# The softmax sum of a cross-attention: transposes on TensorE, or an all-reduce over the partitions on GpSimd

### Which function is being tuned?

```python
x = x + cross_attention(layernorm(x), ctx_1024, ...)   # the change is in here
x = x + self_attention(layernorm(x), ...)
x = x + quantised_ffn(layernorm(x), ...)

# cross_attention: B = 8 batches, 64 queries, 1601 keys of width 512, 16 heads of 64
scores = einsum('bhqd,bhkd->bhqk', q * SCALE, k)
attn = softmax(scores, axis=-1)
out = einsum('bhqk,bkhd->bqhd', attn, v) @ w_out + b_out
```

### Which lines change?

The sum over the partitions is no longer made by four transposes, a reduction, a reciprocal of 4 columns, a copy, four transposes and a copy by ScalarE. GpSimd sums acc over the partitions into all of rec by partition_all_reduce, behind its work of the next stage of scores, and VectorE inverts the 512 columns of rec in place, behind the eleventh p_lo of the following stage.

```diff
-    def a_rec(act, u):
-        act.wait_ge(s_db, u + 1)
-        act.activation(rec[:, :], banks[SUM_COLS][:, :], ACT.Copy).then_inc(s_rec, 1)
...
-    def v_den(dve, u, first=False):
-        dve.wait_ge(s_dt, u + 1)
-        dve.tensor_reduce(col[:, 2, :], banks[SUM_ROWS][:, :].rearrange("p (j n) -> p j n", j=4), AX.X,
-                          ALU.add).then_inc(s_dcol, 1)
-        dve.wait_ge(s_dcol, u + 1)
-        dve.reciprocal(col[:, 3, :], col[:, 2, :]).then_inc(s_drec, 1)
-        dve.wait_ge(s_drec, u + 1)
-        if not first:
-            dve.wait_ge(s_o, C * u)
-        dve.tensor_copy(rec[:, :].rearrange("p (j n) -> p j n", j=4),
-                        col[:, 3, :].unsqueeze(2).to_broadcast([P, 4, P])).then_inc(s_drep, 1)
+    def v_den(dve, u):
+        dve.wait_ge(s_total, u + 1)
+        dve.reciprocal(rec[:, :], rec[:, :]).then_inc(s_rec, 1)
...
+    def g_total_ready(pool, u, first=False):
+        pool.wait_ge(s_sum, (KT - 1) * (u + 1))
+        if not first:
+            pool.wait_ge(s_o, C * u)
+
+    def g_total(pool):
+        pool.partition_all_reduce(rec[:, :], acc[:, :], P, bass.bass_isa.ReduceOp.add).then_inc(s_total, 1)
...
-    def t_den_rows(pe, u, last=False):
-        pe.wait_ge(s_sum, (KT - 1) * (u + 1))
-        pe.wait_ge(s_out, KT * (u + 1 if last else u + 2))
-        for j in range(4):
-            ins = pe.transpose(banks[SUM_ROWS][:, j * P:(j + 1) * P], acc[:, j * P:(j + 1) * P], ident[:, :])
-        ins.then_inc(s_dt, 1)
-
-    def t_den_cols(pe, u):
-        pe.wait_ge(s_drep, u + 1)
-        for j in range(4):
-            ins = pe.transpose(banks[SUM_COLS][:, j * P:(j + 1) * P], rec[:, j * P:(j + 1) * P], ident[:, :])
-        ins.then_inc(s_db, 1)
...
         for k in range(KT):
             t_pv(pe, b, half, k, first, last)
-            if k == 0:
-                if not last:
-                    t_max_rows(pe, u + 1)
-                t_den_rows(pe, u, last)
+            if k == 0 and not last:
+                t_max_rows(pe, u + 1)
             if k == 1 and not last:
                 t_max_cols(pe, u + 1)
-            if k == 4:
-                t_den_cols(pe, u)
...
@@ dve_pv
-        v_den(dve, u, first)
         for k in range(3):
             v_sub(dve, v, vh, k)
...
             v_plo(dve, v, vh, k)
+            if k == KT - 3:
+                v_den(dve, u)
...
     def pool_s(pool, b, half):
         if half:
             for k in range(KT):
+                if k == KT - 1:
+                    g_total_ready(pool, 2 * b)
                 g_nat(pool, b, k)
                 if k == 3:
                     g_store(pool, b - 1, half)
         else:
             g_store(pool, b - 1, half)
             for i in range(C, QP):
+                if i == QP - 1:
+                    g_total_ready(pool, 2 * b - 1)
                 g_aq(pool, b, i)
+        g_total(pool)
```

More of the change, by code:

```diff
@@ L154, in build @@
                 ("ostage", [P, C, HALF], F32),
-                ("col", [P, 4, 4], F32),
+                ("col", [P, 4], F32),
                 ("stats", [P, RT, 6], F32), ("mv", [P, RT, 2], F32),
@@ L427, in attention @@
     absorbed_dram, sums_dram = dram["absorbed"], dram["sums"]
-    MAX_ROWS, MAX_COLS, SUM_ROWS, SUM_COLS, OUT = 1, 3, 2, 0, 4
+    MAX_ROWS, MAX_COLS, OUT = 1, 3, 4
     s_rawt, s_nat = M["s_rawt"], M["s_nat"]
@@ L438, in attention @@
     s_sum = sem("sum_step")
-    s_dt, s_dcol, s_drec, s_drep = sem("sum_transposed"), sem("sum_column"), sem("sum_inverted"), sem("sum_repeated")
-    s_db, s_rec = sem("sum_broadcast"), sem("inverse_copied")
+    s_total, s_rec = sem("sum_over_keys"), sem("inverse_ready")
     s_nhi, s_nlo = sem("nat_hi_ready"), sem("nat_lo_ready")
@@ L548, in v_mcol @@
         dve.wait_ge(s_mt, u + 1)
-        dve.tensor_reduce(col[:, 0, :], banks[bank][:, :].rearrange("p (j n) -> p j n", j=4), AX.X, ALU.max).then_inc(s_mcol, 1)
+        dve.tensor_reduce(col[:, :], banks[bank][:, :].rearrange("p (j n) -> p j n", j=4), AX.X, ALU.max).then_inc(s_mcol, 1)
         dve.wait_ge(s_mcol, u + 1)
         dve.tensor_copy(mx[:, :].rearrange("p (j n) -> p j n", j=4),
-                        col[:, 0, :].unsqueeze(2).to_broadcast([P, 4, P])).then_inc(s_mrep, 1)
+                        col[:, :].unsqueeze(2).to_broadcast([P, 4, P])).then_inc(s_mrep, 1)
     def v_sub(dve, u, half, k):
@@ L592, in g_sum @@
             if not first:
-                pool.wait_ge(s_dt, u)
+                pool.wait_ge(s_total, u)
             before = scores[:, half, 0, :]
@@ L682, in t_scores @@
             pe.wait_ge(s_aq_lo, QP * (b - 1) + C * (half + 1))
-            pe.wait_ge(s_rec, u - 1)
             pe.wait_ge(s_mcol, u)
-            pe.wait_ge(s_dcol, u - 1)
         if k >= 3 or not first or half:
@@ L754, in pe_s, with act_pv @@
             t_scores(pe, b, half, k)
-    def act_pv(act, b, half, first=False, last=False, next_s=True, w=None):
+    def act_pv(act, b, half, first=False, next_s=True, w=None):
         u, v, vh = 2 * b + half, 2 * b + half + 1, 1 - half
@@ L766, in act_pv @@
             a_aq(act, b + 1, 1)
-        if last:
-            a_rec(act, u)
-            return
         a_exp(act, v, vh, 0)
@@ L777, in act_pv @@
                 a_aq(act, b + 1, 2 + k // 2)
-            if k == 5:
-                a_rec(act, u)
             if next_s and KT - 4 <= k < KT - 1:
@@ L931, in pool_begin @@
                 g_nat(pool, 0, k - 3)
+        g_total_ready(pool, 0, first=True)
+        g_total(pool)
     def pe_begin(pe):
@@ L1128, in cross_pe @@
     def cross_pe(pe):
-        pe.wait_ge(s_rec, UNITS)
-        pe.wait_ge(s_dcol, UNITS)
+        pe.wait_ge(s_mcol, UNITS)
+        pe.wait_ge(s_sub, KT * UNITS)
         for n in range(N):
@@ L1193, in _ @@
             act_pv(act, NB - 1, 0, next_s=False, w="quantise")
-            act_pv(act, NB - 1, 1, last=True)
             cross_act_wv(act)
@@ L1241, in _ @@
             g_store(pool, NB - 1, 0)
+            g_total_ready(pool, UNITS - 1)
+            g_total(pool)
             g_store(pool, NB - 1, 1)
```

### What does the profiler show before the change?

The page is one execution under the profiler, slowest core; times in us unless marked ns, Lnnn a source line. Parts: engine busy times, 40 slices in busy tenths (PEclk is TensorE's granted clock), DMA queues, the critical chain, the costliest instruction groups (busy, mean ns, idle before and its releaser), DMA issues. The chain is left out here.

```text
span 1510.0 us, 21040 instructions
## 1 busy us (share of the span) xinstructions
PE 1383.9 (92%) x6306; PEld 1095.1 (73%) x6306; DVE 992.8 (66%) x1373; ACT 714.3 (47%) x1216; POOL 644.0 (43%) x491
## 2 busy tenths in 40 slices
PE   4979799999999999999989999999999998887258
PEld 3667578888888888888878878887888786665133
DVE  5545975756666665666547676667667675695976
ACT  3434654554455445544544355435543533462545
POOL 2411962554346434634454347334723441242510
PEclk9989999999999999999999999999999998998559
DMA  5863324251435244333423353325233526785000
GB/s 180 254 194 98 106 74 138 91 167 54 134 108 154 73 121 132 111 111 98 147 79 104 98 161 100 111 97 174 80 111 109 169 77 205 259 254 135 0 1 28
DMA packets 117568, 184.83 MB, mean 122 GB/s; under 512 B 11512, under 2 KB 48888, under 8 KB 117504
## 3 DMA queue, kind: packets, MB, share of 16 engines
q1 hardware_dynamic: 109312, 163.65, 34.7%
q0 software_dynamic: 7040, 19.40, 5.3%
q10 hardware_dynamic: 1152, 1.05, 0.2%
HBM read 149.99 MB, written 36.70 MB: 124 GB/s over the span
## 5 line engine op out<-in xcount | busy, mean ns | idle before, releaser
L82 PE MATMUL psum<-aq_hi,ct_hi 128*128 128x512 f32 (+1 forms) x832 | 328.6, 395 | 18.4 <-DVE ct_lo L530 18.4
L82 PE MATMUL psum<-p_hi,nat_hi 128*128 128x512 f32 (+1 forms) x832 | 331.5, 398 | 5.8 <-DVE ostage L583 5.8
L83 PE MATMUL psum<-aq_lo,ct_hi 128*128 128x512 f32 (+1 forms) x832 | 327.0, 393 | 0.0
L84 PE MATMUL psum<-p_hi,nat_lo 128*128 128x512 f32 (+1 forms) x832 | 326.9, 393 | 0.0
L83 PE MATMUL psum<-p_lo,nat_hi 128*128 128x512 f32 (+1 forms) x832 | 326.7, 393 | 0.0
L84 PE MATMUL psum<-aq_hi,ct_lo 128*128 128x512 f32 (+1 forms) x832 | 326.3, 392 | 0.0
L598 POOL TENSOR_TENSOR acc<-scores,acc 128x512 f32<-128x512 f32 (+1 forms) x176 | 275.2, 1564 | 87.5 <-ACT scores L500 78.3
L545 DVE TENSOR_TENSOR mx<-scores,mx 128x512 f32<-128x512 f32 (+1 forms) x176 | 139.1, 790 | 189.4 <-ACT scores L495 189.4
L495 ACT ACTIVATE scores<-psum 128x512 f32<-128x512 f32 (+1 forms) x208 | 124.4, 598 | 287.0 <-PE psum L84 286.9
L564 DVE TENSOR_TENSOR p_lo<-scores,p_hi 128x512 fp32r<-128x512 f32 (+1 forms) x208 | 179.7, 867 | 103.4 <-ACT p_hi L507 56.6
L500 ACT ACTIVATE scores<-scores 128x512 f32<-128x512 f32 (+1 forms) x208 | 129.5, 630 | 198.4 <-DVE scores L557 198.0
(11 more groups left out here) (189 smaller groups left out, 1395.7 us busy)
## 6 DMA issues: line engine op xcount, KB each, us to landing
rawt<-in_ctx_t SPq DMA_DIRECT2D x208, 256.0 KB, 2.8
nat_raw<-in_ctx SPq DMA_DIRECT2D x96, 256.0 KB, 2.8
ctx_sums<-ostage POOLq DMA_DIRECT2D x16, 1024.0 KB, 7.6
aq_raw<-in_L_ffn_w SPq DMA_DIRECT2D x64, 256.0 KB, 3.0
sums_raw<-ctx_sums SPq DMA_DIRECT2D x32, 512.0 KB, 5.5
absorbed_q<-stage SPq DMA_DIRECT2D x32, 448.0 KB, 4.5
aq_raw<-absorbed_q SPq DMA_DIRECT2D x56, 256.0 KB, 3.5
w_quantised<-w_out SPq DMA_DIRECT2D x24, 128.0 KB, 2.8
```

The costliest lines, as they stand in the source:

```text
L82: mm(out, wh, xh, start=first, stop=False)
L83: mm(out, wh, xl, start=False, stop=False)
L84: return mm(out, wl, xh, start=False, stop=last)
```

### How long did it take before?

| what | before |
|---|---|
| median of 3 runs | 1512.67 us (1511.22 to 1514.76) |
| the profiled execution's own time, and its span | 1512.17 us, 1510.0 us |
| TensorE busy, whole span | 1383.9 us (92%) |
| TensorE busy from 150 to 1280 us, granted clock there | 1106.99 of 1130 us, 0.99 |
| VectorE, ScalarE, GpSimd busy from 150 to 1280 us | 741.99, 542.56, 541.82 us |
| an ordinary matmul of the attention, start to start | 0.23 us (0.39 us each, overlapping) |
| TensorE idle before scores, released by VectorE's ct_lo, in all | 18.4 us, 11 times; 1.5 us in each of three stretches with a quantising turn |
| p_lo on VectorE released by GpSimd's acc, in all | 46.2 us, 58 times |
| transposes of the sums | 64 from acc and those from rec, 0.27 us each |
| aq_hi, which GpSimd's first two aq_lo of batch 4 read | ready at 765.77 us |
| GpSimd idle before the first sum of a unit, after the scores of a first half | 14.1 us (at 698.7 and at 999.7 us) |
| the same after the scores of a second half | 3.6 us (at 927.2 us) |
| second half: last sum of GpSimd done, scores of the next unit on TensorE | 950.6 us, about 957 us; their first ct_lo done at 951.1 us |
| reduction, copy of the sums on VectorE | 0.68 us, 0.43 us |

### What did the forecast say?

The prediction took TensorE to bound the stretch from 150 to 1280 us; 1512.7 - 14.4 for the transposes + 5 for the reciprocal gave 1503 us, with the all-reduce hidden. Range 1497 to 1590 us; faster 0.47, slower 0.45.

### Faster or slower?

New time over old: 1.058, so slower.

| what | before | after |
|---|---|---|
| median of 3 runs | 1512.67 us | 1599.73 us (1596.94 to 1600.7) |
| ratio to before, 95% interval | 1 | 1.058 (1.056 to 1.060) |
| span of the profiled execution | 1510.0 us | 1599.0 us |
| TensorE busy | 1383.9 us | 1386.3 us |
| GpSimd busy | 644.0 us | 703.4 us |

What follows compares the result with a forecast made beforehand.

Steps and rivals of the forecast that it cites:

- need not be paid each time: GpSimd's all-reduce: its start-up was expected not to recur at each call, though the one earlier call took 13 us.
- The 512 columns to add only little: GpSimd's all-reduce: summing 512 columns instead of two was expected to add only little to the start-up.
- Up to roughly 14 to 16 us a call hides: GpSimd's all-reduce: 14 us idle after first halves; after second halves 3.6 idle, some 6 early, about 3 at sums' end.
- absorbed: The two-column all-reduce in the kernel before: its 13 us on GpSimd were read as costing no time.
- The transposes, 14.4 us: TensorE: two groups of four transposes per unit removed, 0.45 us a group, 32 groups, 14.4 us saved.
- Busy for 98% of a stretch: TensorE from 150 to 1280 us: taken as the bound, so work leaving its queue leaves the time unless operands come late.
- The reciprocal, 3.4 us each and 5 us in all: VectorE's 512-column reciprocal before the second ct_lo: estimated 3.4 us; costs about 2 us in each of three quantising turns.
- The prediction's strongest rival: All-reduce: 13 us paid every call plus 8 for 512 columns, 8 tight units some 5 us late, 1550 us; nearly as likely.

### Why was the prediction wrong?

The prediction was 1503 us with a range of 1497 to 1590, forecasting faster; measured were 1599.73 us. The main cause is the all-reduce on GpSimd: each call holds that engine for 16.3 us (16 to 19 over the calls), of which only 3.25 are the instruction and 13.1 the way over to it and back, paid in each of the 16 units. VectorE may not overwrite the scores before GpSimd has read them, so it waits, and TensorE waits for VectorE. With a GpSimd copy of 0.61 us in place of the all-reduce the kernel took 1512.3 us, so the all-reduce is worth 87 us.

- **The start-up "need not be paid each time": wrong, and the step that failed.** The prediction put the start-up of the all-reduce at nothing in its sum. The trace of before had one such call, of two columns, and 13.1 us went with its 0.37 us of instruction. I read this rightly as the call's cost and then hoped, without a reason, that it was paid once. The trace after has changes of GpSimd's configuration ahead of and behind each group of all-reduces, with a gap of 5.6 to 8.3 us ahead of each of the 16 calls, and of 6.7 to 7.7 us behind, where ordinary work follows. With the call split into two back to back there is no gap between them and the time stayed (1598.9 us, one run), so it is the going over that costs, and a kernel that goes back to ordinary operations after each call pays both ways each time. With an all-reduce of only 2 columns, behind a copy in place of the large one, the kernel still took 1572.2 us.
- **"The 512 columns to add only little": 2.8 us a call (3.25 against 0.41), worth about 27 us.** It is little beside the start-up, but stands on top of it with the slack already used up. (The kernel with 2 columns, one run, has a copy of 0.6 us beside it, so its calls are 2.1 us shorter in all.)
- **"Up to roughly 14 to 16 us a call hides": right in one half, wrong in the other.** Behind the scores of a first half it held: with the all-reduce only there, and copies elsewhere, the kernel took 1520.8 us, and in the attention only the turns in which VectorE also quantises weights show TensorE waiting longer than with copies alone (5.1 to 6.2 us against 1.9 to 2.0). For the calls behind a second half the prediction's own terms (3.6 us of idle time of GpSimd, 6 us by which ct_lo was early, 3 us at the end of GpSimd's sums) add up to 12.6 us and not to 14, less than the 13.1 us that the one call of before had shown. Measured, GpSimd held for 16.3 us left TensorE waiting 7.3 us there, and held for 14.2 us (all-reduce of 2 columns with a copy) left it waiting 5.2: some 9 us hide. These are the 3.6 us of idle and the 6 us by which ct_lo was early. The 3 us more that I had added for the end of GpSimd's sums weren't there: in such a stage VectorE waits for GpSimd at nearly every p_lo (some 0.6 us each), so a late sum makes all that follow late. And the one call of before, "absorbed" in my reading, was not: TensorE had waited 3.9 us for VectorE, which had waited 6.9 us for that same call, as these rows of the kernel before show.

```profile
771.12 0.17 DVE L658 TENSOR_SCALAR scale<-gmax 128x2 f32<-128x2 f32 x1 [6.92 <-POOL gmax L1237]
772.25 0.43 DVE L551 COPY mx<-col 128x512 f32<-128x512 f32 x1
772.81 1.11 PE L705 MATMUL psum<-ident,mx 128*128 128x128 f32 x4 [3.89 <-DVE mx L551]
```

The outcome after the change is nine waits of TensorE of 5 to 8 us, one of 17.7 us in the first turn and one of 18.3 us at the last unit.

- **The clock: not in the sum.** After an idle time of 7.3 us TensorE ran ten matmuls at a granted clock of 0.50, 2 us more, and such slow stretches follow the other long waits too. With the same 6178 matmul instructions it was busy 15.5 us longer than in the kernel with the copies (1386.3 against 1370.8), and idle 70.4 us longer (212.7 against 142.3); these make up the 85.9 us between the two profiled spans.
- **The transposes, 14.4 us: near as work, too much as time.** With the copy for the all-reduce, TensorE was busy 13.1 us less over the whole span and idle 16.2 us more, and the kernel took as long as before (ratio 1.0007, 0.9989 to 1.0025). With the reciprocal cut to 4 columns as well it was faster by 0.3% only (0.17 to 0.43%), 4 us by the medians; its fastest run, the profiled one, was 11 us below the median of before, with TensorE busy 15.7 us less and idle 3.3 us more over its span. Busy for 98% of a stretch is not bound by TensorE in all of it: TensorE's waits for VectorE in the first turn, the quantising turns and at the last unit show where VectorE sets the end, and there less work for TensorE is more waiting. That this accounts for all of the missing 10 us isn't shown; the spread between executions of one kernel, 5 to 10 us, is as large.
- **The reciprocal, 3.4 us each and 5 us in all: right in its duration (3.34 us), near in its effect.** Cutting it to 4 columns gave 6 us with the copy in place of the all-reduce (1512.3 to 1506.6) and 10 us with the all-reduce (1599.7 to 1589.6).
- **The prediction's strongest rival had the true mechanism.** It said that the 13 us are paid at every call, with 8 us on top for 512 columns, and 1550 us. The price of a call was put too high (21 against 16.3 us) and the hidden part too high by more (14 to 16 against some 9 behind a second half), so that the time went beyond even the upper bound, 1590.

### What carries over to other kernels?

Before an operation of another kind is put on GpSimd among ordinary ones, look for the gaps before and behind such a call, not at its duration: here 0.4 to 3.3 us of instruction held the engine for 13 us or more, every time that it went over and back. If it has to be, put it where that engine idles about that long (eight calls behind 14 us of idle cost 8.5 us, the other eight 79 us), or do several calls in a row. And take the work off a busy engine only as far as it ends the stages: read for each kind of stage which engine's wait comes last.

### What did the runs show of the hardware?

- An all-reduce over 128 partitions takes 0.41 us for 2 columns, 1.81 or 1.88 us for 256 and 3.25 us for 512 of float32; in the changed kernel 5.6 to 8.3 us of idle time stood ahead of it and 6.7 to 7.7 us behind it, and neither shows as an instruction of that length. The Trainium skill, GPSIMD Engine Reference, section "Instruction dispatch", has about 6 us for a first call to loaded code; the gap ahead agrees at 5.6 to 6.4 us for most calls, and the way back costs as much again.
- VectorE's reciprocal of 512 float32 columns takes 3.34 us, where a subtraction of as many took 0.68 us.
- TensorE's clock was granted at 0.50 for 4.4 us after 7.3 us of idling, and at 1.00 behind it.
